# The routed feed-forward stage of a decoder, rewritten around one loop, with its first bias in the activation

## What was changed

The feed-forward stage gets one unrolled loop over the 20 units and no output phase. A row in x_sorted is now 132 wide: its 128 values, the route probability and its row number; unused slots get row numbers behind the real ones. All 40 sorted tiles are loaded at once into one SBUF tile in ten DMAs. The first product is computed with the hidden dimension on the partitions, in four pieces of 128 a tile, from a copy of the expert's first weights that DVE makes for each tile; ACT adds the bias inside the gelu, in four pieces a tile, and the hidden tile isn't turned. DVE then forms x plus the scaled bias, adds the scaled product, and takes the statistics; POOL computes the power, ACT the normalised row, and POOL scatters each tile to the output by row number with an indirect DMA. The router holds six turned groups in flight, splits their evacuation between ACT and DVE, and adds the logit bias once. The first bias is loaded as 128x4x8 values, not replicated over the partitions.

```diff
+    W = 132
+    PM, ID = D, D + 1
+    GROUP = 4
+    XB, HR, RING = 6, 3, 3
...
+    x_sorted = nc.dram_tensor("x_sorted", [SLOTS * P, W], F32, kind="Internal").ap()
+    sorted_in = x_sorted.rearrange("(g j p) d -> g p j d", p=P, j=GROUP)
...
+        w1t = [[s.sb(f"w1t{k}{t}", [P, F]) for t in range(2)] for k in range(2)]
+        b1 = s.sb("b1", [P, FC, E])
...
+            sp.wait_ge(filled, 2)
+            sp.dma_start(x_sorted.rearrange("(n p) d -> p n d", p=P), xs[:]).then_inc(zeroed, 16)
...
+            sp.wait_ge(zeroed, 16)
             sp.wait_ge(scattered, 16 * NTILE)
-
-            def step(u, k, a, b, c):
-                if a:
-                    wait(sp, pe_x, "xT", u - 2)
-                    sp.dma_start(xs[k][:], sorted_in[u]).then_inc(xs_ld[k], 16)
-            three_deep(sp, SU, step)
-
-            def store(u, k):
-                wait(sp, dve_o, "xo", u)
-                sp.dma_start(rows_out[u], xo[:]).then_inc(st, 16)
-            two_deep(sp, U, lambda u, k: None, store)
-            sp.wait_ge(st, 16 * U)
+            for i in range(SLOTS // GROUP):
+                sp.dma_start(xs[:, i * GROUP:(i + 1) * GROUP, :], sorted_in[i]).then_inc(xs_ld[i], 16)
+            for k in range(RING):
+                sp.wait_ge(x_st[k], 32 * len(range(k, SU, RING)))
...
+            def turn(u):
+                pe.wait_ge(x_ld[u], 16)
+                if u >= XB:
+                    evacuated(u - XB)
                 for t in range(NT):
-                    m = pe.transpose(xps[k][:, t * P:(t + 1) * P], xt[k][:, t, :], ident[:])
-                m.then_inc(pe_r.sem, pe_r.step("xT"))
-
-            def logits(u, k):
-                wait(pe, act_r, "xT", u)
-                wait(pe, dve_l, "lg", u - 1)
+                    m = pe.transpose(turned[u % XB][:, t * P:(t + 1) * P], x[:, u * NT + t, 0:D], ident[:])
+                m.then_inc(xT_mm, 1)
+
+            def logits(u):
+                evacuated(u)
                 for t in range(NT):
-                    m = pe.matmul(lps[:, t * E:(t + 1) * E], xT[k][:, t * P:(t + 1) * P], sw[:], start=True, stop=True)
-                m.then_inc(pe_l.sem, pe_l.step("lg"))
-            two_deep(pe, U, turn, logits)
-
-
-            wait(pe, dve_p, "one", 0)
+                    n = u * NT + t
+                    m = pe.matmul(lps[:, n * E:(n + 1) * E], xT[u][:, t * P:(t + 1) * P], sw[:], start=True, stop=True)
+                m.then_inc(lg_mm, 1)
+            for u in range(U + 2):
+                if u < U:
+                    turn(u)
+                if u >= 2:
+                    logits(u - 2)
+
...
+            def turn_sorted(u):
+                pe.wait_ge(xs_ld[2 * u // GROUP], 16)
+                ahead_of(pe, xsT_done, u - 1)
+                for t in range(2):
+                    m = pe.transpose(xps[u % 2][:, t * P:(t + 1) * P], xs[:, 2 * u + t, 0:D], ident[:])
+                m.then_inc(xsT_mm, 1)
+
+            def hidden(u):
+                pe.wait_ge(xsT_done, u + 1)
+                for t in range(2):
+                    n = 2 * u + t
+                    pe.wait_ge(w1t_done, n + 1)
+                    ahead_of(pe, g_done, n - HR + 1)
+                    for c in range(FC):
+                        m = pe.matmul(hps[n % HR][:, c, :],
+                                      w1t[u % 2][t][:, c * P:(c + 1) * P],
+                                      xsT[u % 2][:, t * P:(t + 1) * P], start=True, stop=True)
+                    m.then_inc(h_mm, 1)
+
+            def outward(u):
+                ex = [pe.value_load(expert[0:1, 2 * u + t:2 * u + t + 1], min_val=0, max_val=E - 1) for t in range(2)]
+                ahead_of(pe, r_done, u - 1)
+                for t in range(2):
+                    pe.wait_ge(g_done, 2 * u + t + 1)
+                    for c in range(FC):
+                        m = pe.matmul(yps[u % 2][:, t * D:(t + 1) * D], g[u % 2][t][:, c, :],
+                                      w2[:, bass.ds(ex[t], 1), c * D:(c + 1) * D].rearrange("p a d -> p (a d)"),
+                                      start=(c == 0), stop=(c == FC - 1))
+                m.then_inc(y_mm, 1)
+            for v in range(SU + 2):
+                if v < SU:
+                    turn_sorted(v)
+                if 1 <= v <= SU:
+                    hidden(v - 1)
+                if v >= 2:
+                    outward(v - 2)
...
+            def turn_sorted(u):
+                sc.wait_ge(xsT_mm, u + 1)
+                ahead_of(sc, h_mm, 2 * (u - 1))
+                A(xsT[u % 2][:], xps[u % 2][:, 0:2 * P], ACT.Copy).then_inc(xsT_done, 1)
+
+            def hidden(u):
+                for t in range(2):
+                    n = 2 * u + t
+                    sc.wait_ge(h_mm, n + 1)
+                    ahead_of(sc, y_mm, u - 1)
+                    for c in range(FC):
+                        i = A(g[u % 2][t][:, c, :], hps[n % HR][:, c, :], ACT.Gelu_apprx_tanh, bias=b1s[:, n, c:c + 1])
+                    i.then_inc(g_done, 1)
+
+            def normalise(u):
+                k = u % RING
+                sc.wait_ge(shift_done, u + 1)
+                ahead_of(sc, x_st[k], 32 * (u // RING))
+                for t in range(2):
+                    i = A(xo[k][:, t, :], r[k][:, t, :], ACT.Identity, bias=shift[k][:, t:t + 1],
+                          scale=rstd[k][:, t:t + 1])
+                i.then_inc(xo_done, 1)
+            for v in range(SU + 3):
+                if v < SU:
+                    turn_sorted(v)
+                if v >= 3:
+                    normalise(v - 3)
+                if 1 <= v <= SU:
+                    hidden(v - 1)
...
+            done("chosen", V.tensor_tensor(ended[:], expf[:].unsqueeze(2).broadcast_to([P, SLOTS, E]),
+                                           index[:, 0:E].unsqueeze(1).broadcast_to([P, SLOTS, E]), ALU.is_equal))
+            done("b1p", V.tensor_tensor(b1p[:], ended[:].unsqueeze(2).broadcast_to([P, SLOTS, FC, E]),
+                                        b1[:].unsqueeze(1).broadcast_to([P, SLOTS, FC, E]), ALU.mult))
+            done("b1s", V.tensor_reduce(b1s[:], b1p[:], axis=AX.X, op=ALU.add))
+
+            def targets(i):
+                dve.wait_ge(xs_ld[i], 16)
+                V.tensor_copy(to[:, i * GROUP:(i + 1) * GROUP], xs[:, i * GROUP:(i + 1) * GROUP, ID]).then_inc(to_done, 1)
+
+            def first_weights(u):
+                ex = [dve.value_load(expert[0:1, 2 * u + t:2 * u + t + 1], min_val=0, max_val=E - 1) for t in range(2)]
+                for t in range(2):
+                    ahead_of(dve, h_mm, 2 * u + t - 3)
+                    V.tensor_copy(w1t[u % 2][t][:], w1[:, bass.ds(ex[t], 1), :].rearrange("p a f -> p (a f)")).then_inc(w1t_done, 1)
+
+            def residual(u):
+                ex = [dve.value_load(expert[0:1, 2 * u + t:2 * u + t + 1], min_val=0, max_val=E - 1) for t in range(2)]
+                for t in range(2):
+                    n = 2 * u + t
+                    i = V.scalar_tensor_tensor(xb[u % 2][:, t, :], b2[:, bass.ds(ex[t], 1), :].rearrange("p a d -> p (a d)"),
+                                               xs[:, n, PM:PM + 1], xs[:, n, 0:D], ALU.mult, ALU.add)
+                i.then_inc(xb_done, 1)
+
+            def outward(u):
+                k = u % RING
+                dve.wait_ge(y_mm, u + 1)
+                dve.wait_ge(xb_done, u + 1)
+                ahead_of(dve, xo_done, u - RING + 1)
+                for t in range(2):
+                    i = V.scalar_tensor_tensor(r[k][:, t, :], yps[u % 2][:, t * D:(t + 1) * D],
+                                               xs[:, 2 * u + t, PM:PM + 1], xb[u % 2][:, t, :], ALU.mult, ALU.add)
+                i.then_inc(r_done, 1)
+                dve.wait_ge(r_done, u + 1)
+                for t in range(2):
+                    i = V.bn_stats(stats[:, t, :], r[k][:, t, :])
+                i.then_inc(st_own, 1)
+                dve.wait_ge(st_own, 2 * u + 1)
+                for t in range(2):
+                    i = V.bn_aggr(mv[k][:, t, :], stats[:, t, :])
+                i.then_inc(st_own, 1)
+                dve.wait_ge(st_own, 2 * u + 2)
+                V.tensor_scalar_add(mv[k][:, :, 1], mv[k][:, :, 1], EPS).then_inc(var_done, 1)
+
+            def shifted(u):
+                k = u % RING
+                dve.wait_ge(rstd_done, u + 1)
+                V.scalar_tensor_tensor(shift[k][:], mv[k][:, :, 0], -1.0, rstd[k][:], ALU.mult,
+                                       ALU.mult).then_inc(shift_done, 1)
+            first_weights(0)
+            for v in range(SU + 3):
+                if v % 2 == 0 and v < SU:
+                    targets(v // 2)
+                if v >= 3:
+                    shifted(v - 3)
+                if 2 <= v <= SU + 1:
+                    residual(v - 2)
+                if 1 <= v < SU:
+                    first_weights(v)
+                if 2 <= v <= SU + 1:
+                    outward(v - 2)
...
+            G.memset(xs[:], 0.0).then_inc(filled, 1)
```

(162 more changed lines are left out.)

116 lines of the change are left out of this document (16 added, 100 removed).

## The program it belongs to

```python
# t: 4096 x 128, E = 8 experts, F = 512
logits = t @ switch_w + switch_b
route_prob = softmax(logits); route_prob_max = max(route_prob); routes = argmax(route_prob)
for e in range(8):
    y = gelu(t @ w1[e] + b1[e]) @ w2[e] + b2[e]
    out = where(routes == e, y, out)
x = layernorm(x + out * route_prob_max)
```

## Baseline

| what | value |
|---|---|
| profiled execution | 1712.86 us |
| its span in the profile | 1711.1 us |
| mean granted TensorE clock, share of full | 0.853 |
| PE busy | 1248.1 us (73%) |
| DVE busy | 1171.9 us (68%) |
| ACT busy | 790.5 us (46%) |
| POOL busy | 843.8 us (49%) |
| HBM read, written | 67.90 MB, 20.19 MB |
| feed-forward stage: first load issued, next stage's first load issued | 807.89 us, 1084.02 us |

### One profiled run, no edit

The page is one execution under the profiler, slowest core; times in us unless marked ns, Lnnn a source line. Parts: engine busy times, 40 slices in busy tenths (PEclk is TensorE's granted clock), DMA queues, the critical chain, the costliest instruction groups (busy, mean ns, idle before and its releaser), DMA issues. The chain is left out here.

```text
span 1711.1 us, 24889 instructions
## 1 busy us (share of the span) xinstructions
PE 1248.1 (73%) x7364; PEld 698.3 (41%) x7365; DVE 1171.9 (68%) x2248; ACT 790.5 (46%) x1281; POOL 843.8 (49%) x889
## 2 busy tenths in 40 slices
PE   4789988998974989996548950289999995674333
PEld 1334443344422556664426630145555553442221
DVE  1799999999993368886414444366776762677886
ACT  3778678767840234442123320046666674222322
POOL 1798898998982033433151136376666640220000
PEclk9899999999997899998569985589999998555666
DMA  4121133123203000000721112100000001111111
GB/s 141 47 99 63 61 100 106 45 74 104 87 21 75 0 15 27 23 24 20 262 98 45 48 40 64 46 11 11 17 17 14 8 8 31 31 37 50 37 45 35
DMA packets 87900, 89.26 MB, mean 52 GB/s; under 512 B 9952, under 2 KB 76064, under 8 KB 87168
## 3 DMA queue, kind: packets, MB, share of 16 engines
q1 hardware_dynamic: 83648, 79.44, 14.8%
q0 software_dynamic: 3008, 6.82, 1.4%
q10 hardware_dynamic: 1152, 1.85, 0.3%
HBM read 67.90 MB, written 20.19 MB: 51 GB/s over the span
## 5 line engine op out<-in xcount | busy, mean ns | idle before, releaser
L655 POOL TENSOR_TENSOR mb_g<-mb_h,mb_crep 128x1024 f32<-128x1024 f32 x128 | 300.5, 2362 | 52.1 <-DVE mb_h L586 44.1
L586 DVE TENSOR_TENSOR_SCAN mb_h<-mb_dA,mb_dBx 128x1024 f32<-128x1024 f32 x128 | 291.3, 2276 | 9.0 <-issue 8.1
L349 PE MATMUL mb_yps<-mb_g,mb_ident 128*128 128x512 f32 x512 | 247.2, 606 | 27.4 <-POOL mb_g L655 27.4
L579 DVE TENSOR_TENSOR mb_dBx<-mb_du,mb_dBx 128x1024 f32<-128x1024 f32 x128 | 154.8, 1209 | 39.7 <-POOL mb_du L687 32.6
L459 ACT ACTIVATE mb_dA<-mb_dl,mb_a_neg 128x510 f32<-128x510 f32 x256 | 166.1, 709 | 21.0 <-DVE mb_h L586 18.7
L1885 DVE TENSOR_REDUCE sa_mx<-sa_mps 128x3 f32<-128x384 f32 x256 | 130.5, 551 | 55.0 <-PE sa_mps L1695 52.9
L1812 ACT ACTIVATE sa_p<-sa_sps 128x384 f32<-128x384 f32 x256 | 112.1, 493 | 95.6 <-PE sa_sps L1711 93.9
L349 PEld LDWEIGHTS mb_yps<-mb_g,mb_ident 128*128 128x128 f32 x512 | 96.1, 191 | 121.1 <-issue 68.1
L989 POOL TENSOR_TENSOR xa_e<-xa_e,xa_rc 128x1024 f32<-128x1024 f32 x32 | 60.2, 1903 | 113.3 <-DVE xa_rc L964 113.3
L336 PE MATMUL mb_dBx<-mb_bc,mb_sel 128*128 128x512 bf16 x256 | 78.2, 388 | 11.6 <-DVE mb_h L586 11.6
L157 POOL TENSOR_TENSOR qf_rstd<-qf_mv,qf_half_neg 128x4 f32<-128x4 f32 x8 | 8.1, 1007 | 145.1 <-DVE qf_mv L141 145.1
(11 more groups left out here) (347 smaller groups left out, 3013.4 us busy)
## 6 DMA issues: line engine op xcount, KB each, us to landing
mb_crep<-mb_c_rows SPq DMA_DIRECT2D x64, 512.0 KB, 4.0
ff_w<-ff_w_w SPq DMA_DIRECT2D x2, 2048.0 KB, 14.7
x_sorted<-ff_zeros SPq DMA_DIRECT2D x1, 2560.0 KB, 11.4
ff_xs<-x_sorted SPq DMA_DIRECT2D x20, 128.0 KB, 2.1
y_sorted<-ff_ys POOLq DMA_DIRECT2D x20, 128.0 KB, 2.2
mb_xt<-x SPq DMA_DIRECT2D x8, 256.0 KB, 4.1
x<-mb_xo SPq DMA_DIRECT2D x8, 256.0 KB, 2.3
xa_xt<-x SPq DMA_DIRECT2D x16, 128.0 KB, 2.1
```

What stands on the lines that cost most here:

```text
L349: m = pe.matmul(yps[:], ident[:], g[S % R][:, e, :], start=False, stop=(i == Q - 1 and e == 1))
L579: V.tensor_tensor(dBx[S % RP][:], du[j][:].unsqueeze(1).broadcast_to([P, 2, N]), dBx[S % RP][:], ALU.mult).then_inc(dBx_done, 1)
L586: V.tensor_tensor_scan(h[S % R][:].rearrange("p e n -> p (e n)"), dA[S % R][:].rearrange("p e b t -> p (e b t)"), dBx[S % RP][:].rearrange ...
L655: G.tensor_tensor(g[S % R][:], h[S % R][:], crep[:, 2 * i:2 * i + 2, :], ALU.mult).then_inc(g_done, 1)
```

## Expected

DVE's program, serial through POOL, was taken as the likely bound of the expert loop at 5.2 us a unit; 71 us less there, 4 in the router and 2 of clock made 77 less: 1647 us, range 1628 to 1669.

## Measured

The edit saved 3.3% of the run time.

The changed kernel took 1664.55 us (median of four runs, 1661.86 to 1667.59) beside 1721.84 us for the kernel before on the same chip (1717.94 to 1725.7). The ratio is 0.9668, with a 95% interval of 0.9638 to 0.9698: 57.3 us less.

What follows compares the result with a forecast made beforehand.

Steps and rivals of the forecast that it cites:

- this removal: Feed-forward stage: output phase until 1078.0 us goes, its work rides in the loop; 115 us in place of 186.4, 71 less.
- The pace of the loop: Expert loop: DVE's program, serial through POOL, may bind at 4.5 to 5.6 us a unit; 5.2 taken, 104 us.
- the expert lookups: DVE's program in the expert loop: two pairs of lookups a unit, counted within 4.5 to 5.6 us without their own price.
- other terms: DVE's unit: two weight copies of 0.43 us, four fused passes about 0.3, statistics 1.0, POOL power 1.0 with handover, the shift.
- a milder bad case: Expert loop: milder forms of DVE and POOL holding each other up and table reloads, 6.0 us a unit, kernel at 1663.
- the wait for POOL's power: DVE's unit in the expert loop: a POOL power of 1.0 us with its handover.
- ACT and the four pieces: ACT in the expert loop: eight biased pieces of about 0.3 us, a copy and the norm, near 4 us a unit.
- The feared other side: Expert loop: DVE copies and POOL descriptor writing collide, activation tables reload; 9.5 us a unit, kernel near 1733; slower: 0.01.
- The router: Router before the expert loop: deeper buffers on PE and one logit addition start its 32 scatters about 4 us sooner.
- After the stage: Attention stage after the feed-forward stage: a shorter PE pause before it may return 2 us of clock.
- the loop with its fill and drain: Expert loop: 104 us for the units, 3 to fill and 8 to drain, thus 115 us.
- the stretch of the scatters: Router's 32 scatters: 0.97 us each plus a gap, keeping their length.

## Review

### Why the prediction was right in direction and 17.6 us too low

**What makes the kernel faster.** The old feed-forward stage ended in an output phase in which PE and ACT did nothing: 68.5 us of gathers, residual, norm and stores. The change moves that work into the expert loop and scatters finished rows straight to their places. With only that phase left out of the old kernel it took 67.2 us less (1652.7 against 1719.9 us); the changed kernel, which still does the work, took 57.3 us less (1664.6 against 1721.8). So the removed phase is the main cause of the gain, and the new stage gives about 10 us of it back, almost all in its loop: it runs 128.7 us from the first turned unit to the last scatter, where the old one ran 118.0 to its last store. The prediction counted on this removal, and this part was right.

**The pace of the loop, the step that failed in size.** The prediction took 5.2 us a unit, from a range of 4.5 to 5.6 for DVE's serial program through POOL; it measured 6.12. Over 20 units that is 18 us. The mechanism was right: DVE's program sets the pace, although DVE is busy for only 48% of the loop. TensorE's clock doesn't: a unit in which PE was busy for 5.66 of six us, at a granted clock of 0.72, took 6.04 us, and one with 3.94 us at 1.00 took 6.35, its gap for lookups being longer. The mis-sized term is the expert lookups, the reads of expert numbers from SBUF into registers. The prediction gave them no price of their own; its other terms add up to about 4.2 us (with 0.16 for the shift), so 5.2 left 1.0 us for two pairs a unit and the top of the range 1.4. The trace shows 2.2 us on the mean: 1.25 before the residual and 0.97 before the weight copies. With one of the two pairs taken out (the numbers kept in registers for the residual) the loop ran at 4.81 us a unit and the kernel took 1640.7 us, 23.9 us less. With none on DVE (a fixed expert for each tile, one run of 1636.6 us) it ran at 4.15 us a unit, and PE was the bound, busy for 95% of the time. The other terms held, 0.3 us below their prices together: two weight copies 0.76 us, four fused passes about 0.3 each, statistics 0.91, POOL's power with its handover 0.84.

The prediction also named a milder bad case, 6.0 us a unit and 1663 us, within 2 us of the median. That is luck in the number: it was put down to DVE and POOL holding each other up and to activation tables reloading, and the runs showed neither at that size; the lookups made the 6.12.

**POOL's place in DVE's program.** The prediction counted the wait for POOL's power as part of DVE's unit. Forming the shift after the weight copies instead took the wait away and made the kernel 10.6 us faster (1654.0 us), at 5.58 us a unit; 0.54 of the 0.84 us came back, since the norm and then the gelus on ACT came later and PE waited for them between two tiles, 12.8 us over seventeen units.

**ACT and the four pieces.** The prediction kept ACT near 4 us a unit and off the path. ACT was busy for 3.2 us a unit (54.9 us over seventeen). The eight gelu pieces of a unit take 2.14 us, two gelu instructions, one a tile, 1.24, and with one piece a tile the kernel took 1664.8 us: no difference. The Trainium skill, "ScalarE: Activation LUTs", section "What ACT_TABLE_LOAD costs", gives an ACTIVATE with a pointer bias about 280 ns + 0.833 ns an element and lets neighbours overlap by 93 ns; for 128 columns that would be an estimate of 387 ns each and 294 ns apart. The trace is a little below both: 371 ns each and, from eight in 2.14 us, (2140 - 371) / 7 = 253 ns apart.

**The feared other side.** Activation tables reloading between gelu and norm didn't happen: the changed kernel has one table load of 1.28 us in the whole stage, as the kernel before had. The Trainium skill, "ScalarE: Activation LUTs", section "Table sets: the hidden batching unit", says that cheap functions such as copy and identity are in every set; with copy, identity and gelu alternating here and no further load, the trace agrees. Contention of DVE's copies with POOL's descriptor writing is small, if there is any: an indirect DMA instruction took 1.035 us on the mean in the loop and 0.984 in the router's scatters, and a 128x512 copy on DVE 424 ns, where it had taken 427.

**The router.** The prediction expected the scatters about 4 us sooner, since six turned groups are in flight and the bias is added once. They came 0.4 us later in the stage. PE already set the pace before: one group of four turns and four logit products started every 2.45 us in both kernels (819.26, 821.73, 824.19 us before; 829.86, 832.28, 834.74 after), at a granted clock of 0.50 in both, the lower of TensorE's two levels, 1.2 GHz. PE was busy for 16.7 of 18 us there before and for 19.0 of 19 after, so deeper buffers had little to win: from the first turn to the last logits 20.0 us instead of 21.5. The router's last phase grew by the subtraction, sum, reciprocal and row numbers that now precede the slots, about 1 us (9.4 to 10.3 us from the logits to the first scatter), and the first turn came 0.8 us later after the first load.

**After the stage.** The prediction counted 2 us for TensorE's clock, since PE's pause before the attention stage would be shorter, and 2.7 us less were measured there. PE now pauses 25.2 us instead of some 85, and the first 26 us of that stage show a granted clock of 0.63 where it was 0.50. That the one made the other isn't shown, and one run speaks against it: the old kernel without its output phase paused for only 17.6 us and still showed 0.50 there, with 627.6 us for what follows. Nor do the 2.7 us stand clear of the scatter; the stages ahead, which are the same, differed by 12.3 us between the two executions.

Summed over the one profiled execution of each kernel: 14.7 us too little for the loop with its fill and drain (129.7 us to the end of the last scatter, not 115; the slower units cost 18.4, fill and drain came out 3.7 us shorter), 4.4 us for the router, 1.2 us for the stretch of the scatters, which was to keep its length (45.7 to 46.9 us), and 0.2 us from the last scatter's end to the next load, less 0.7 us behind the stage, make 19.8 us. Between forecast and median lie 17.6; the rest is mostly the kernel before, which took 1721.8 us beside the changed one and 1723.6 in the runs that the forecast started from. What stays open is the cost of the weight copies by themselves: no kernel was run without them, and 0.76 us a unit is only their time in the trace.

### What to carry to other kernels

Add up a serial engine's program, not its busy time: here an engine at 48% bound the loop, because lookups, waits and handovers inside its own instruction order aren't counted as busy. In an unrolled loop, look a value up once and keep it in a register; here one redundant pair of lookups cost 24 us of 1665. A phase in which the matmul engine stands still can be worth nearly its whole length when its work goes into the loop before it (here 57.3 of 68.5 us, and 67.2 with the work simply dropped), but the loop must then be laid out again, with the round trip to another engine covered by work that doesn't depend on it.

### What the runs showed of the hardware

- Two register reads of SBUF values on DVE held up its next instruction for 0.97 us on the mean before the weight copies and 1.25 before the residual, about twice what the forecast pace left for them. The second pair stands behind DVE's wait for POOL, and its gap comes after that wait, not during it. With the shift moved behind the copies the same pair stood behind no wait for POOL, and its gap stayed at 1.19 us in one unit, 20.5 us over seventeen units.
- A wait's label can name the wrong engine even when its last semaphore looks plausible: 24.9 us at the first product were put down to ACT's copy of the turned rows; speeding up ACT by 0.90 us a unit changed nothing, and taking DVE's lookups away reduced that wait to 0.1 us.
- With no lookups on DVE, PE was the limit at 4.15 us a unit for 32 passes of 128 columns and two turns, at a granted clock of 1.00. At 0.72 PE was busy for 5.66 of six us with the same work, so at that clock the loop could not have run at 4.15.
- PE's pause before a stage doesn't by itself tell the clock after it: 0.50 in the next 26 us after a pause of 17.6 us, 0.63 after 25.2 us.
